# A four-part network of 2048 tokens: the turns in which each engine takes its streams' steps are written in another order

### What is the reference?

```python
x = x + LN(attn0(LN(x)))    # 16 heads of 8; q, k = elu+1; kv = k^T v per sequence; out = q kv / (q sum(k))
x = x + LN(ffn0(LN(x)))     # blocks of 32 rounded to FP4 steps under a power-of-two scale, times the weight
x = x + LN(gla(LN(x)))      # 16 query heads on 4 key heads of 64
x = x + LN(experts(LN(x)))  # 8 heads, 1024 experts, 10 chosen per head

# gla
q, k = relu(x @ Wq) * 64**-0.5, relu(x @ Wk)
g = log_sigmoid(x @ Wg1 @ Wg2 + bg2) / 16
S_t = exp(g_t)[:, None] * S_(t-1) + k_t (outer) v_t
o = g_norm * rms_norm(q_t @ S_t) @ Wo

# experts
s1, s2 = q1 @ K1.T, q2 @ K2.T                 # 32 keys each, for every head
vals, idx = top_k(top_k(s1)[:, None] + top_k(s2)[None, :], 10)
h = gelu(x @ W_down[idx]) * softmax(vals)     # idx = i1 * 32 + i2
out = sum(h * W_up[idx])
```

### What does the change do?

The four strings are replaced. Each new string has the same letters in the same numbers as the old one (252 for GpSimd, 477 for ScalarE, 500 for VectorE, 457 for TensorE), and a stream's own steps stay in order, so every engine executes the same instructions, differently interleaved. Counted in the strings, the last F of TensorE stands behind 43 of its 128 X in place of 49, its last G behind 80 in place of 78, and its last M behind 91 in place of 89; the last M of GpSimd stands behind 95 of its 128 A in place of 96, its last T behind 105 in place of 104. In the middle, half of TensorE's G stand behind 16 X or fewer in place of 8 or fewer.

```diff
--- before.py
+++ after.py
@@ -70,25 +70,25 @@
 
 
 TILES = N_TOK // P
-TURNS = dict(POOL="FFFFFFFFGFFFGMMMFFMFTFTTGAMAAAMAAAMAMFFTFGTAMAAATMMAAMATAANFTFFAAAAMMFAMTAANNNGAMAAAAANAAATATANATFAA"
-                  "AFFGNAAMAAAAAAAAANMANNAMMFFTAFTAAATAANMAAAGAAMMMAANNATAATNAAATAANGMAMAAAMANANMANAATAATAAAATNAAAAAMMA"
-                  "AMAMNNNATAAAAAAATTNAAAAAAAANNAAAAAANAAAAAAAAANNANNNN",
-             ACT="FFFFFFFFGGGFFGFFFGGGGMMMGMMGFMMMGGFGGMGFFCMMGFFMHHMHFCMGMHGMCCPPGPPXXGXXGMPPMXCMXGMCMPXPXMMPMGPGPCPF"
-                 "PPPXXXXPMXXXMXMHHHHCMCFMPPCXPGXMXGPPXMPGFCPCXGCMXPFXPXPFPXPXFXCXPPCXXFHPGHPGPHPPHXPCGXXMGPXXGPXMPXMC"
-                 "XXCPGPCXPPMXMXXPPXPMXXCGMFPXMCGPPXXHPPHPHHXMPCXMPFPGMXXPXGMMCXXCGMCPPXGXMPXMPPXPPXXPCGCXGXHPPHPHPHXG"
-                 "MPCXXMGMXPGXMMPCGPCXMXCPPXPMPXXPXXCMPXCXHPGPPHGPHPHXXCXPPXMXPPMPMXXCXXCMPPMPXCXMMPXXMPXPPCXXXCHPPHPP"
-                 "HPHPCXXXXPPXXPCXCXXPPPCXPXPPXPXXCXCXHPHPPHPPHXCXPXPPXXXCPCXPPPXXPXXXXPPPXPXXX",
-             DVE="FFFFFFFFFFFFFFFFFFFFFFFFFFFFFFFFFFGFGFGFGGFGFFGFGMGFFMMFFFFFFFMFMFFGFMFFGMGFFMGFGFFGFMTTFFGGTGMTTTFQ"
-                 "MQMGFCMGFCGMCCGCGFMMCGFMFCFGCGCGCFMCTFFTMCCCTMMFGMMFTTFFCFGMGCFFGMFFGTMGFQFFQFNCGCMTTGGMCFMNTMNFFFFM"
-                 "CCCTFMCTFFCMNCMCCCCFTNCMNQGCQGCCGCCCGCCFFNMNGCFTNGTFCTFGFTTMGGFCCMNCCFTFGNMCFCNFMFFQCFFFQFCGMFGCCNFG"
-                 "MMCGCCGFFFCCNMNFCFFFMGTTFMGGNTFTMMCTCTCCMNNMCCCMQQCGMCCNGMGCGCNGGCCMCNTTCGGTMTTGNMMCCCTMNNMCGQCCQMCG"
-                 "GCMGCCCMGNCCCNCGNCMTTTGTGGMNCCMMTCCNCTNMCQCMCQMMCMCNCCCCNNCMTTTCCCCNCTTCNCCTNCQQCNCCCCCNNCCCCNCCCCCC"
+TURNS = dict(POOL="FFFFFFFFGFFFGMMMFMFFTTFTGAAAAAAAAFFMMFMMATTAATFFGAAAAMMFNAMFMAAAAAAATTAAANATNMAGAAAFMFAMNMFAANATAATA"
+                  "NTAGAAMNAAAMFFAAFMAMAANNAAAATTAATMGNNAAAAMAAAAAMANMANANAATATAAAGTNNAMAAMAAMMANATAAAAAAATANAANTAAANMM"
+                  "AAMNMNAAAATAAATAAATNAANAAAAANAAAAAAAANAAAAAANAANNNNN",
+             ACT="FFFFFFFFGGGFFGFFFGGGGMGMMGMMMMFMGGFGGGMFFGFFCMFHMHMMHGHGMMCCMCPPXPGXPGXXPFPMGXCXMPPXCXMGPPCXMPPPXPMX"
+                 "PXXXMCMCPXXMHHPFHGGHPFXCXGPPFPXFGFMXXPPGXFXPMXMCMMCGPPPPXMXMPCPMXXXPGXXPCGCXHHPGHPPGMHXCXGPMPXMXXPGM"
+                 "CFMPPXXMXCPPMPCPPXXPXMXXGXPGCPCXXHPFHPHGPXXGHMPPCXMGXMPXPCGCMXMPPPCXPXMPMXXXPPMXXCXPGCPXXGHPPHPPHGHX"
+                 "MGXCPMGPXXMXCPXPXMMXCGPPCPMMXXMPXXPPXCXCHPPHGPXXHGPHXPCXXMPPPXPMMCXXCPXPPXMCMPPPXMXMPXMPXCXCXXHPHPPH"
+                 "PPHXCXPPXXXXXPPCXCXPPXCPPXXPXXPPXCPXXCHPHPPHPPHPPCXXXXXXCPCXPPPPPXPXXPPXXXXXX",
+             DVE="FFFFFFFFFFFFFFFFFFFFFFFFFFFFFFFFFFGGFGFGFGGFMFGFGGFFFMMFGFFMGFMFFFGFFMFMFFFGMGFFGFFFGFMTTGFTGFMTTFTG"
+                 "MQFQGFCFGMCGFMCGMFFGFMCMFFCCFGMFCFFFFFCFGCFFFGCMFFCTTMCTCMTFTCMFTCFGFFCQMQMGCGCNGCCFMGMNFNCFCCCMFGGN"
+                 "GCMGFMTTFTMFCMTCCCFTNTCMMGCMNGCFQNFMQGFGMFGCGCFCCCNFCNCMTFFCTGFGMFGFFTFFTTFFMFMCNCGTCCMMCNFCNCMMGQFF"
+                 "QGCFFGFMGCGNCFCCNCCCNCMTTMGGGTTNTMMCTCCCGCMCNMNCGQCMMQGCCGMNCCCGNCCGCNGMTGMGTMMTNCTCTCCGCCNMTMNCQQMC"
+                 "GMCNMCGCCGNCNCMCGTCTGNGMGGTCTCMCMCNCTCMNCTCQMQMCMNCCMNNCCCCCMTTTCTNTCCCCTNCNCQCQNCCCCCNCCNCNCCCCCCCC"
                  "NNNNNNNN",
-             PE="FFFFFFFFFFFGGGFGFFFGFGFGGFGGGMGGGMMGMMMMMMGMFGFMGMGGMMGFGGGMGGMGMBFGBMFBMFMFGMBGFMGBMBFGBGMMGFMGBGGM"
-                "MGMXXGMMGXMMMXXMMXGMGMGMGBXMBGXGBFMGMFGMXXMBMMXBMXXXBXBXBMMFMMGBMGBXMXXGXFBMBFGBFXGXMGXXMGFBFXFBGXXG"
-                "BXGFBXGBXMGBGXMGXMGXXXBMGMXMBXBMBXGXXMGMXGMXGXBGMFXGFMBXXXGMMBMGBXBMXMBFMXMMGBGXXMMBXXGMBMBXGXMBGMGX"
-                "GXXGMMGXGBXXGXGBMBXBGMMBGMXXMBGMXBMMGBXMMGBGXGMXXXMGBXXXBXGMMBXGBGBXBGMXXMXMBMMXXMMBXBXMMBMXMXXMXBMM"
-                "BXXBXBXBBXXXBXXXXXBBXBXXXXBXBXBBXBBXXXXXXXBXXXXXXXBXXXXXB")
+             PE="FFFFFFFFFFFGGGFGFFGFGFGFGGMGFGGGGMGMMMGMMGMMGMMFGFGMGGGMMGFMGGGMMFGBFFBFBGFMFBGMBMGFMMGBGMMBGMGBMGGM"
+                "MGXXMFGMXFMMXGXMXBMXBXBMGMGMBXGFXMXMBXXMXGXGBMBFXGBGMGBGFXFMXGFMXFGMMFGMBXFMMMXMBXXXMBGMGBGMGXXGBMMX"
+                "GBMGXGBXGBGXMBGMBXXMMXXBMXXMMFMBGMFGBMXGBXGXGXMGXXXBGMMBGMFXBGBGXXGXXBMGBMXMMXBXXMMGMBMGBXBMMXGXXGMB"
+                "XXXGXXGMBGMGXBGMBGXBMGMBXGMMXBXMXXXGMBMBXXBMMXMGMBGMMGBXXGBGXBGXXXXXBGMGBXMMXMBMMXBXMBXBMXXMXMMBMXBX"
+                "XMMXBXBBXBXXXXXXBXBXBXBXXBXXBXXBXBXXBBXXXXXXXBXXXBXXXXXXB")
 
 
 def in_turn(*layers):
```

### Where does the old version spend its time?

The page is one execution under the profiler, slowest core; times in us unless marked ns, Lnnn a source line. Parts: engine busy times, 40 slices in busy tenths (PEclk is TensorE's granted clock), DMA queues, the critical chain, the costliest instruction groups (busy, mean ns, idle before and its releaser), DMA issues.

```text
span 656.0 us, 8719 instructions
## 1 busy us (share of the span) xinstructions
PE 501.9 (77%) x2825; PEld 410.6 (63%) x2825; DVE 473.8 (72%) x1829; ACT 456.5 (70%) x604; POOL 364.2 (56%) x283
## 2 busy tenths in 40 slices
PE   3412977799796795979769989997997797586766
PEld 2311655567674783869557777796786676475555
DVE  5555479787588988895998889767886848376522
ACT  3201325266894866988858887996999578889993
POOL 3012024455347455666767766686579368578671
PEclk9855899999798998898997998998999879788879
DMA  7000000000000000000000000000000000000000
GB/s 210 2 16 0 1 16 1 0 1 0 1 1 0 2 1 0 9 0 1 0 1 1 9 0 2 1 9 1 1 9 0 1 0 9 0 1 9 0 9 8
DMA packets 8127, 5.58 MB, mean 9 GB/s; under 512 B 1665, under 2 KB 7698, under 8 KB 8082
## 3 DMA queue, kind: packets, MB, share of 16 engines
q1 hardware_dynamic: 8082, 5.03, 2.6%
HBM read 3.98 MB, written 1.05 MB: 8 GB/s over the span
## 4 chain that ended last, share of the span: by engine, by line
DVE 37%; PE 31%; issue 13%; POOL 10%; ACT 8%; DMA 1%; SPq 1%; POOLq 0%; DVEq 0%; ACTq 0%
POOL grid L371 6%; PE ps L1144 4%; DVE nrm L850 3%; PE ps L1334 3%; DVE kv_add L990 3%; DVE cand_rest L754 3%; DVE y L850 2%; PE ps L1252 2%; PE ps L1089 2%; ACT grid L512 2%; PE ps L1302 2%; PE ps L1119 2%; DVE att L1007 2%; PE ps L1311 2%; DVE top L749 2%
## 5 line engine op out<-in xcount | busy, mean ns | idle before, releaser
L371 POOL TENSOR_TENSOR grid<-scores 128x1024 f32<-128x1024 f32 x128 | 244.5, 1931 | 31.7 <-PE ps L1144 31.6
L1144 PE MATMUL ps<-ident,grid 128*128 128x128 f32 x1024 | 137.1, 287 | 16.0 <-DVE hT L800 9.3
L512 ACT ACTIVATE grid<-grid,neg_last 128x1024 f32<-128x1024 f32 x128 | 142.5, 1139 | 7.6 <-DVE last_log L771 6.6
L1144 PEld LDWEIGHTS ps<-ident,grid 128*128 128x128 f32 x1024 | 125.7, 150 | 29.8 <-ACT grid L521 16.8
L521 ACT ACTIVATE grid<-grid,last_log 128x1024 f32<-128x1024 f32 x128 | 141.7, 1137 | 0.2
L394 POOL TENSOR_TENSOR rstd<-var_eps,neg_half 128x4 f32<-128x4 f32 (+1 forms) x20 | 23.1, 1157 | 77.4 <-DVE var_eps L836 77.3
L433 POOL TENSOR_TENSOR qs<-qs,rms 128x512 f32<-128x512 f32 x32 | 41.0, 1287 | 28.7 <-ACT rms L630 28.7
L1302 PE MATMUL ps<-att,v_bd 128*128 128x256 f32 x128 | 38.8, 408 | 16.4 <-DVE att L1007 9.5
L1089 PE MATMUL ps<-a3T,w_downT 128*128 128x256 f32 x128 | 37.3, 417 | 14.1 <-ACT gl L482 7.7
L732 DVE MAX8 best<-scores 128x8 f32<-128x32 f32 x256 | 25.3, 176 | 28.8 <-issue 28.8
L1252 PE MATMUL ps<-a2T,w_q 128*128 128x256 f32 x128 | 35.5, 401 | 7.7 <-DVE k_bd L962 5.6
(11 more groups left out here) (190 smaller groups left out, 1075.5 us busy)
## 6 DMA issues: line engine op xcount, KB each, us to landing
xin<-in_L_attn_x SPq DMA_DIRECT2D x4, 256.0 KB, 2.8
out<-x SPq DMA_DIRECT2D x8, 128.0 KB, 1.8
qs<-in_L_attn_Wq SPq DMA_DIRECT2D x1, 512.0 KB
qs<-in_L_attn_Wo SPq DMA_DIRECT2D x1, 512.0 KB
w_downT<-in_L_ffn_W_down SPq DMA_DIRECT2D x1, 512.0 KB, 4.6
w_up<-in_L_ffn_W_up SPq DMA_DIRECT2D x1, 512.0 KB, 5.8
w_qkv<-in_L_attn_Wqkv SPq DMA_DIRECT2D x1, 192.0 KB, 2.9
w_k<-in_L_attn_Wk SPq DMA_DIRECT2D x1, 128.0 KB
```

The lines of the kernel that those rows point to most:

```text
L371: pool.tensor_tensor(grid[:, n % GB, :, :], s[:, 2 * h, :].unsqueeze(2).broadcast_to([P, NS, NS]), s[:, 2 * h + 1, :].unsqueeze(1).broadca ...
L512: nc.scalar.activation(g, g, ACT.Prelu, bias=neg_last[:, k % SLOTS, h:h + 1], alpha=STEEP).then_inc(X["cut_done"], 1)
L1144: last = mm(ps[:, 5 + c // 4, (c % 4) * P:(c % 4 + 1) * P], w[:, c * P:(c + 1) * P], ident[:, :], is_transpose=True, start=(h == 0 and c % ...
```

### What were the times without the change?

| | before |
|---|---|
| time, median of 3 runs | 658.58 us (658.34 to 660.38) |
| the profiled execution's own time | 657.74 us |
| its span in the profile | 656.0 us, 8719 instructions |
| TensorE busy | 501.9 us (77%) |
| VectorE busy | 473.8 us (72%) |
| ScalarE busy | 456.5 us (70%) |
| GpSimd busy | 364.2 us (56%) |

### What happened to the run time?

The edit saved 6.0% of the run time.

The median fell from 659.48 us (658.34 to 665.38) to 620.76 us (619.32 to 623.07), a ratio of 0.9399 with a 95% interval of 0.9335 to 0.9463. The forecast was 656.0 us, 646 to 667. The profiled execution has a span of 619.0 us.

The account below looks back on a forecast made before the run. No single engine was taken to bound the kernel, with the slack at its ends. A gain of 4.6 less 1.9, or 2.7 us, took 658.6 to 655.9 us; it predicted 656.0 us, range 646 to 667.

Parts of the forecast that it names:

- The change removes and adds no instruction. It moves waits.: Whole kernel: the same instructions are only interleaved differently, so the change acts through waits; no size of its own.
- The 10.83 us behind the row: Tail: an unexplained wait of 10.83 us between the last unit's final layer norm at 553.00 and the last two tiles.
- The packed middle has at most some 7 us per hundred to give; the slack lies at the ends.: 400 to 500 us: TensorE busy 92.63 us, ScalarE 91.44, so little to gain; TensorE busy 48.82 of the first 100.
- The sum, 4.6 less 1.9 is 2.7 us.: Tail: two grids of ScalarE work moved out gain 4.6 us, GpSimd's last M one grid the other way costs 1.9.
- The fronts that come earlier: Front against the experts: TensorE's last F behind 43 grids in place of 49; no time of its own given.
- The granted clock hardly moves: Granted clock: 0.78 to 0.86 in the thin stretches and 0.98 in the packed one, should hardly move.
- The way to the other side: Tail: last unit's layer norms four grids of 1.93 us later, last two tiles follow, 666 us; slower overall given 0.34.

### Why was the prediction wrong?

The main cause of the measured 6% is that the new order lets VectorE wait less, inside its own instructions, for GpSimd's grid additions (the 1.93 us sums of two score lists). The 1829 VectorE instructions took 473.8 us before and 428.9 us after. Two kinds of them, the layer norms' normalising step and the attention's state update, were given a form that doesn't wait for GpSimd; it leaves out 8 of 128 columns, and in the state update an addition. In the old order the kernel then took 621.31 us, a ratio of 0.9405, against 0.9399 for the whole change; in the new order 613.29 us, 0.9262. So the two orders lie 6.0 points (39 us) apart with these waits and 1.4 points (9 us) without them. Putting as much plain VectorE work back into the reshaped old order, at the places of the waits, brought back 25 of its 39 us.

- **"The change removes and adds no instruction. It moves waits."** True, but from it the forecast took every instruction's duration as fixed and put what VectorE loses beside GpSimd at nothing, and this is the step that failed. A normalising step that mostly lasts 0.34 us lasted 1.95 us when it started just behind an addition of 1.91 us. Such waits inside instructions added up to 89.6 us before and 45.0 us after. They count as busy, so no idle time and no row of the waits shows them; the chain of the kernel before did show them, and the forecast went by its row "553.00 3.80 DVE y L850 x2" without asking why two normalising steps took 3.80 us where others take 0.7. It also took them for the last unit's final layer norm; they belong to the first of its two, and the second's ran at 580.14 us. The 10.83 us behind the row, which it called unexplained, were VectorE's idle time until ScalarE had written the next tile's scores at 569.40 us.
- **"The packed middle has at most some 7 us per hundred to give; the slack lies at the ends."** It was read from one stretch, 400 to 500 us. From 200 to 400 us TensorE was busy for 82 and 84 us per hundred and ScalarE for 75 and 80, and VectorE's 84 and 88 contained the waits. The last attention unit's result came at 518.9 us in place of 550.5: 31.6 us of the span's 37.0 were gained before it, and the tail behind it gave 5.4.
- **The sum, 4.6 less 1.9 is 2.7 us.** It priced two grids of ScalarE's work that leave the tail, less one of GpSimd's that enters it, by the strings. Nothing shows that these terms exist; the time that moved was some fourteen times as large. Counting letters tells how streams stand to each other, not which VectorE instruction meets which addition.
- **The fronts that come earlier.** They do: the fourth front's result at 328 us in place of 380. With both kinds of instruction reshaped, the new order is 1.4 points (9 us) faster than the old one, and other waits that remain are in that; how much the earlier fronts are worth by themselves was not measured. The reshaped old order reached 621.31 us with the fourth front's result at 374 us.
- **The granted clock hardly moves.** Right for the stretches it named: 0.98 and 1.00 from 400 to 500 us, 0.86 and 0.87 from 500 to 600. It rose in the middle, from 0.91 to 0.98 between 200 and 300 us, and over the span from 0.90 to 0.925, and TensorE's busy time for the same matmuls fell by 12.8 us. The clock rose as much, from 0.89 to 0.90 up to 0.92 to 0.93, where the old order was kept and the two kinds no longer waited, so it comes with the gain and is no separate cause that needs the new order; its share of the gain was not measured.
- **The way to the other side** (the last unit four grids later, 666 us) did not come; the last unit came 31.6 us earlier.

What stays open is how a wait is priced. With 50.4 us of plain VectorE work put back where the waits had been, 25 of the 39 us returned, half a microsecond for each, and 38 us spread evenly cost 15 us in the new order and 17 us in the reshaped old one. The waits of the state updates, 15.8 us, were worth 16 us when taken away alone, of which plain work put back 8. Whether the rest belongs to the waits or to the work that those runs leave out was not settled. Why the new strings meet fewer additions was not found out; the traces show only where: the attention's tails and state updates fell from 32 to 6 us of waits, the fronts' normalising steps from 18 to 7.

### What carries over to other kernels?

Before an order of instructions is priced, compare the minimum and the maximum duration of each kind: a VectorE instruction between SBUF tensors whose maximum is the length of a GpSimd instruction is probably waiting inside its busy time, and the timeline shows whether both end together. That time can be won by order, as here, or by the form of the instruction: reading 5 rows of 24 into one run of 120 cost 0.05 us more each and took away waits of up to 1.6 us. That form left 8 of the 128 columns out, and one that covers them all was not run. A wait taken away or an instruction added was worth 0.4 to 1.0 us per us in this kernel, so it is priced by a run, not by its sum.

### What did the hardware show that was not expected?

- A VectorE instruction of 8 columns (L771, shortest 0.157 us) took 1.89 us behind a GpSimd addition. The wait doesn't depend on the VectorE instruction's size.
- The two engines alternated: GpSimd's next instruction started 0.04 to 0.06 us before VectorE's next normalising step, so each of a group of four met one of its own (three additions and a multiplication), 6.45 us for four. The last three of them:

```profile
338.10 1.91 POOL L371 TENSOR_TENSOR grid<-scores 128x1024 f32<-128x1024 f32 x1
338.14 5.03 DVE L850 TENSOR_SCALAR a<-x,mv,rstd 128x128 f32<-128x128 f32 x3
339.96 1.26 POOL L433 TENSOR_TENSOR qs<-qs,rms 128x512 f32<-128x512 f32 x1
341.18 5.64 POOL L371 TENSOR_TENSOR grid<-scores 128x1024 f32<-128x1024 f32 x3
```

- VectorE instructions with a PSUM source never showed it (0.693 us at most for L1018; the durations of every such kind lie within 0.07 us before and after), nor did the statistics of an SBUF tile (0.265 to 0.296 us in 137).
